# A two-stage attention and gated-recurrence kernel on eight cores: a new prologue, projections three slots ahead, row scores shifted by half a step

## The chip, the cores and the metric

One Trainium2 chip, all 8 of its cores. Every core runs the same program on its own data. The metric is the device time in microseconds (us) of the slowest core. The profile is one execution, read on core 1.

## What is computed

The reference is one transformer-like layer on x of shape 8 batches x 512 tokens x 128 channels, in fp32:

```
mod = silu(c) @ wmod                      -> sa, ca, ga, sb, cb, gb for each batch
h   = layernorm(x) * (1 + ca) + sa
q   = h @ W_dq.T @ W_uq.T  (16 heads of 8);  c_kv = h @ W_dkv.T  (64)
attn = causal softmax(q @ k_eff @ c_kv.T / sqrt(8));  y = attn @ c_kv @ v_eff
x   = x + gate(ga) * y
h   = layernorm(x) * (1 + cb) + sb
for each batch t = 0..7 (a scan):  c = sigmoid(...) * c + sigmoid(...) * tanh(...)
x   = x + gate(gb) * tanh(h @ wo.T + c_final @ uo.T + bo)
```

## The kernel before

Each core owns the 64 query tokens of every batch whose index is congruent to its number modulo 8 (`own`), and needs all 512 keys. The keys and queries are kept as a high and a low float32r part; three copies of 32 rows (high, low, high) are stacked on 96 partitions in `Kst` and `Qst`. Two further rows (`MAX_ROWS`) carry the negated row maximum as high and low parts, against rows of ones in `Kst`, so that the scores come out of TensorE with the maximum already subtracted.

Work for one batch b passes through these steps, each a small function inside `build`:

- VectorE takes the statistics (`stats1`), GpSimd the power -0.5 and the normalisation (`normalise`), TensorE transposes (`turn`), ScalarE applies scale and shift into `hT` (`modulate`).
- The projections: `keys`, `values` and `queries` on TensorE into the two banks of `psM`; ScalarE copies the high parts (`high_keys`, `high_queries`, `copy_values`), VectorE subtracts the low parts (`low_keys`, `low_queries`). The keys then go to `scratch` in DRAM (`keys_out`) and come back stacked by three transfers (`keys_in`); the queries are stacked by GpSimd (`stack_queries`).
- The row scores: eight items `row_scores(b, i)` on TensorE into the two halves of `psA`, each reduced to its maximum by VectorE (`reduce`, a masked add and max of 256 or 512 columns). Item i waits until item i-2 is reduced. `negate` makes the negated high and low parts, `turn_maxima` transposes them, `copy_maxima` copies them, and `maxima_in` sends them with one transfer into the last rows of `Qst`.
- The scores proper: five items `scores(b, i)` into the halves of `psB`, each followed by `exp` on ScalarE into `P`; then `weigh` multiplies with the values (64 matmuls into `psY`) and `copy_y` copies out.
- The second half of the layer, for groups of one or two batches (`GROUPS`): `turn_y`, `invert`, `scale`, `residual`, `norm_stats2`, `power2`, `norm_apply2`, `turn2`, `modulate2`, `gate_biases`, `gate_inputs`, and one `finish_gates` -> `gate_act` -> `update` per batch of the recurrence. `residual_gates` builds the two gates `gate[:, 0]` and `gate[:, 1]` once.

The order is written out by hand for each engine, by slots: `for s in SLOTS[:-1]: step(s)` and a `last_step`. Every engine executes its list strictly in order, and semaphores tie the lists together. Before the change slot s holds `scores(s)`, all eight `row_scores(s + 2)`, the projections of batch s + 4 and `weigh(s - 1)`; the slots are -4 to 7. Around the slots there are `keep_clock` matmuls on the constant `share`, whose results nobody reads. The second half of the layer for group k starts in slot 2k + 3 (`post_of`) and enters the gates one slot later (`gates_in`).

The lines of the profile that the text speaks of: L503 `reduce`, L477 and L481 `stats1`, L488 `low_keys`, L494 `low_queries`, L512 and L514 `negate`, L596 to L606 `split_biases`, L612 `first_rows`, L677 `set_state` (the scaling of six weight matrices by VectorE); L338 `modulate`, L378 `exp`, L386 `copy_maxima`; L755 all plain matmuls (to be told apart by their tiles), L765 `turn`, L812 `turn_maxima`, L865 `turn_y`, L873 `turn2`, L903 `gate_state`; L224 `keys_out`, L234 `keys_in`, L244 `maxima_in`, L248 the load of `X`.

## Time and profile before

| | us |
|---|---|
| median of 3 runs | 145.54 (145.23 to 145.58) |
| the profiled execution: its time | 145.92 |
| its span, first to last instruction, slowest core | 143.7 |
| spans of the eight cores | 141.2 to 143.7 |
| TensorE busy (matmul) | 120.6 (84% of the span) |
| VectorE busy | 89.8 (63%) |
| ScalarE busy | 56.1 (39%) |
| GpSimd busy | 47.8 (33%) |

The span is 2.2 us shorter than the time of the same execution; what lies around it is start and end of the program. Busy shares are an average over stages with different limits, so the stages have to be read one at a time. On TensorE the 86 `keep_clock` matmuls (12.7 us into `psY`, 12.1 us into `psM`) are part of the busy time and compute nothing that is read.

### The profile page before, as it was taken

Reading aid. Unit: us, or ns where it says so; the run is one execution under the profiler, and the core shown is the slowest. Engines: PE = TensorE matmul, PEld = TensorE weight load, DVE = VectorE, ACT = ScalarE, POOL = GpSimd, SP = SyncE. Lnnn points to the kernel's source line nnn. Section 1 sums busy time; section 2 is a strip of 40 time slices with the busy share of each in tenths; the row PEclk is TensorE's granted clock in tenths of the full one; section 3 lists DMA queues with packets and bytes.
Section 4 is the critical chain, followed back from the end, with each engine's and each line's share of the span. In section 5 each row is a group of like instructions: output and inputs, shape, how many; then the busy total and the mean of one; then the engine's idle time right before and its main releaser. Section 6 shows DMA issues by size and latency. Waiting matters only on the chain.

```text
span 143.7 us, 3271 instructions; the slowest of 8 cores (141.2 to 143.7 us)
## 1 busy us (share of the span) xinstructions
PE 120.6 (84%) x1210; PEld 95.1 (66%) x1210; DVE 89.8 (63%) x360; ACT 56.1 (39%) x120; POOL 47.8 (33%) x45
## 2 busy tenths in 40 slices
PE   7589896799697998989989965899996999995880
PEld 2156593777465685876876962798884889684750
DVE  6647439329797989959968759635876014665023
ACT  2101235153241665464465551235445465421111
POOL 8491643945829176364372005000001000111000
PEclk9999999779999999999999998579999999999555
DMA  3993058846796764538138308000000000000002
GB/s 101 215 318 116 2 178 222 281 137 140 218 213 188 175 193 153 115 146 193 33 146 215 143 14 219 3 5 0 2 7 0 7 0 7 0 0 0 5 0 73
DMA packets 8032, 15.03 MB, mean 105 GB/s; under 512 B 784, under 2 KB 1488, under 8 KB 8016
## 3 DMA queue, kind: packets, MB, share of 16 engines
q1 hardware_dynamic: 7440, 13.27, 32.5%
q10 hardware_dynamic: 576, 1.55, 4.3%
q8 instruction: 10, 0.16, 0.5%
q14 instruction: 6, 0.05, 0.1%
HBM read 10.30 MB, written 4.46 MB: 103 GB/s over the span
## 4 chain that ended last, share of the span: by engine, by line
PE 58%; DVE 25%; issue 5%; ACT 5%; DMA 5%; SPq 0%; DVEq 0%
PE psM L755 17%; PE psB L755 12%; PE psY L755 9%; PE psA L755 7%; DVE psA L503 7%; DMA W<-w 5%; PE psG L755 3%; PE psG L903 3%; DVE nmp L512 2%; DVE Qn L494 2%; PE psB L903 2%; DVE xn L612 2%; ACT Qn L360 2%; DVE bm L503 1%; PE psM L765 1%
## 5 line engine op out<-in xcount | busy, mean ns | idle before, releaser
L503 DVE CUSTOM_DVE_ANT_0 psA<-psA,causal_a 128x256 f32<-128x256 f32 x64 | 35.5, 569 | 12.8 <-PE psA L755 12.5
L378 ACT ACTIVATE P<-psB 128x512 f32<-128x512 f32 x40 | 23.8, 597 | 23.1 <-PE psB L755 22.9
L755 PE MATMUL psA<-Kst,Qst 96*128 96x256 f32 x64 | 25.4, 427 | 6.8 <-DVE bm L503 6.6
L755 PE MATMUL psB<-Qst,Kst 98*128 98x256 f32 (+3 forms) x128 | 24.2, 303 | 0.0
L755 PEld LDWEIGHTS psB<-Qst,Kst 98*128 98x128 f32 x128 | 18.5, 197 | 2.4 <-issue 1.2
L755 PEld LDWEIGHTS psA<-Kst,Qst 96*128 96x128 f32 x64 | 12.4, 197 | 10.4 <-DVE bm L503 9.7
L300 POOL TENSOR_TENSOR rstd<-varp,expo 128x1 f32<-128x1 f32 (+1 forms) x5 | 2.7, 544 | 49.6 <-DVE varp L555 49.6
L270 POOL TENSOR_TENSOR rstd<-varp,expo 128x4 f32<-128x4 f32 x8 | 8.1, 1012 | 27.3 <-DVE varp L484 27.3
L292 POOL TENSOR_TENSOR Qst<-Qn,W 96x1024 fp32r<-96x1024 f32 x8 | 15.1, 1890 | 4.4 <-PE psB L755 2.3
L755 PE MATMUL psY<-share 96*128 96x256 bf16 (+1 forms) x38 | 11.7, 383 | 1.0 <-POOL share L265 1.0
L755 PE MATMUL psY<-P,Va 128*32 128x32 f32 (+3 forms) x512 | 12.4, 248 | 0.0
L755 PE MATMUL psM<-share 96*128 96x192 bf16 (+1 forms) x48 | 12.1, 262 | 0.0
L755 PEld LDWEIGHTS psY<-P,Va 128*32 128x32 f32 x512 | 10.5, 117 | 1.7 <-issue 0.8
L755 PE MATMUL psB<-causal_b,ident_b 128*128 128x128 bf16 (+2 forms) x48 | 10.7, 250 | 0.0
L338 ACT ACTIVATE hT<-psM,modc 128x512 f32<-128x512 f32 x8 | 6.2, 777 | 11.5 <-PE psM L765 11.5
L755 PE MATMUL psM<-hT,WK 128*128 128x512 f32 x16 | 9.7, 693 | 1.1 <-ACT hT L338 1.1
L570 DVE SCALAR_TENSOR_TENSOR uu<-G,state 128x64 f32<-128x64 f32 x8 | 1.8, 224 | 14.2 <-ACT G L409 14.2
L755 PE MATMUL psM<-hT,WQ 128*96 128x64 f32 x64 | 9.4, 305 | 1.4 <-DVE Kn L488 1.4
L755 PEld LDWEIGHTS psM<-WV,hT 128*128 128x128 f32 x64 | 9.3, 209 | 1.8 <-issue 1.5
L494 DVE TENSOR_TENSOR Qn<-psM,Qn 32x256 fp32r<-32x256 f32 x8 | 3.4, 422 | 10.0 <-ACT Qn L360 10.0
L755 PEld LDWEIGHTS psM<-hT,WQ 128*96 128x96 f32 x64 | 8.1, 191 | 2.1 <-DVE Kn L488 2.1
L755 PE MATMUL psM<-WV,hT 128*128 128x128 f32 x64 | 9.3, 293 | 0.0
(125 smaller groups left out, 200.8 us busy)
## 6 DMA issues: line engine op xcount, KB each, us to landing
Kst<-scratch SPq DMA_DIRECT2D x24, 256.0 KB, 4.2
scratch<-Kn SPq DMA_DIRECT2D x8, 512.0 KB, 3.6
X<-xk SPq DMA_DIRECT2D x8, 256.0 KB, 4.5
W<-w ACTq DMA_DIRECT2D x1, 768.0 KB, 10.4
W<-w ACTq DMA_DIRECT2D x1, 384.0 KB, 6.1
XO<-xo SPq DMA_DIRECT2D x1, 256.0 KB, 4.7
out<-XO SPq DMA_DIRECT2D x2, 128.0 KB, 1.8
W<-w ACTq DMA_DIRECT2D x1, 199.0 KB, 4.7
```

Source lines behind the costliest of these rows:

```text
L270: pool.tensor_tensor(rstd[:, b % 2], varp[:, b % 2], expo[:, :], ALU.pow).then_inc(S["rstd1"], 1)
L292: pool.tensor_tensor(Qst[b % KBUF][0:STACK].rearrange("p g (j h q) -> p (g j) h q", j=NT, h=HG), q.unsqueeze(2).to_broadcast([STACK, n, HG ...
L300: pool.tensor_tensor(rstd2[p], varp2[p], expo[p, 0:1], ALU.pow).then_inc(S["rstd2_done"], 1)
L338: act.activation(hT[:, b % 2], psM[:, 0], ACT.Identity, bias=modc[:, 0, b:b + 1], scale=modc[:, 1, b:b + 1]).then_inc(S["h_done"], 1)
L360: act.activation(Qn[:, b % 2], psM[0:STACK, 1, 0:NG * TQ], ACT.Copy).then_inc(S["q_high"], 1)
L378: act.activation(P[b % 2][:, i], psB[:, (B_ITEMS * b + i) % 2], ACT.Exp, scale=SCALE)\
L494: dve.tensor_tensor(Qn[r, b % 2], psM[r, 1, 0:NG * TQ], Qn[r, b % 2].bitcast(f32), ALU.subtract)\
L503: dve.tensor_tensor_reduce(o, o, causal_a[:, 512 - n:512], 1.0, LOWEST, ALU.add, ALU.max, bm[:, b % 2, i:i + 1]).then_inc(S["a_reduced"], 1)
L512: dve.tensor_scalar(nmp[:, j, 0:A_ITEMS], bm[:, j], -1.0, None, ALU.mult).then_inc(S["nm_done"], 1)
L612: last = dve.tensor_scalar(xn[:, 0, t], X[:, 0, t], mv[:, 0, t, 0:1], rstd[:, 0, t:t + 1], ALU.subtract, ALU.mult)
L755: return pe.matmul(o, l, r, start=start, stop=stop)
L903: last = pe.matmul(gates_of(b)[:, j], w(name), state[:, :], start=False, stop=stop and j == 2, skip_group_check=second)
```

## The change

- Slots start at -1 instead of -4. What the first three slots did for batches 0 and 1 is written out as a prologue.
- In the prologue the keys of batch 0 do not go through DRAM: `stacked_keys(g)` multiplies with a stacked weight `WK3` (three copies side by side, as `WQ3` for the queries), one matmul of 512 columns for each of the 4 groups; ScalarE and VectorE write high and low parts straight into `Kst[0]` (`high_stacked`, `low_stacked`). The keys of batch 1 are stacked by twelve transfers inside on-chip memory (`stack_keys`), six issued by SP and six by ScalarE's queue. Batch 1 is normalised by ScalarE (`normalise_rows`, with a `row_shift` from VectorE).
- The projections run three slots ahead (s + 3), not four. Slot s holds `row_scores(s + 1, 4..7)` and `row_scores(s + 2, 0..3)`: the maxima of a batch are finished in the middle of the slot before its scores.
- The maxima: `negate` is gone. `bm` itself is transposed; ScalarE copies the high part, `low_maxima` on VectorE subtracts the low part, and the rows of `Kst` hold -1. Two transfers of one row each replace the one of two rows.
- Transfers: `W64` is first on ScalarE's queue; `wmod` comes in two parts; the large rest of the weights is issued by SP; two of the rows of `Kst` come by a transfer and not by a memset of GpSimd; the load of `X[s + 5]` is issued at the end of slot s on SP, behind `keys_in(s + 3)`.
- The residual gates are built in `psG` in slots 0 and 1. The second half of the layer starts one slot earlier (slot 2k + 2), and `last_step` is reordered.
- `keep_clock` uses all 128 rows of `share`; there are 9 + 6 in the prologue, none in slots -1 to 4, one of 256 columns in front of each item in slots 5 and 6 (192 before, from slot 4), and three of 256 and eight of 512 columns in the last step.

The diff, cut:

```diff
+        def stack_keys(e, b, groups):
+            for source, parts, done in ((0, (0, 2), "k_high"), (1, (1,), "k_low")):
+                e.wait_ge(S[done], b)
+                for g in groups:
+                    for part in parts:
+                        e.dma_start(Kst[b % KBUF][part * ROWS:(part + 1) * ROWS, g].bitcast(f32),
+                                    Kn[g * ROWS:(g + 1) * ROWS, b % 2, source].bitcast(f32))\
+                         .then_inc(k_in[b % KBUF], 16)
...
-        SLOTS = range(-4, B)
+        SLOTS = range(-1, B)
...
+            for b in range(4):
                 sp.dma_start(X[:, b], xk[b]).then_inc(x_in[b], 16)
+            c0, c1 = LOADS["w_rest"]
+            sp.dma_start(W[:, c0:c1], w128[:, c0:c1]).then_inc(S["w_rest"], 16)
...
-                sp.wait_ge(S["nm_copied"], b + 1)
-                if b >= KBUF:
-                    sp.wait_ge(S["b_ready"], B_ITEMS * (b - KBUF + 1))
-                dst = Qst[b % KBUF][STACK:STACK + MAX_ROWS].bitcast(f32)
-                sp.dma_start(dst.rearrange("p g c -> p (g c)"), nmT[:, b % 2]).then_inc(m_in[b % 2], 16)
+                for i, (part, done) in enumerate(((mxh, "mx_high"), (mxl, "mx_low"))):
+                    sp.wait_ge(S[done], b + 1)
+                    if i == 0 and b >= KBUF:
+                        sp.wait_ge(S["b_ready"], B_ITEMS * (b - KBUF + 1))
+                    dst = Qst[b % KBUF][STACK + i:STACK + i + 1].bitcast(f32)
+                    sp.dma_start(dst.rearrange("p g c -> p (g c)"), part[:, b % 2].bitcast(f32))\
+                        .then_inc(m_in[b % 2], 16)
...
+            stack_keys(sp, 1, range(0, NG // 2))
             for s in SLOTS:
-                if has(s + 7) and s + 7 >= 3:
-                    sp.dma_start(X[:, s + 7], xk[s + 7]).then_inc(x_in[s + 7], 16)
-                if s == -3:
-                    sp.dma_start(XO[:, :, :], xo).then_inc(S["xo_in"], 16)
+                if has(s + 3):
+                    keys_out(s + 3)
+                if has(s + 1):
+                    maxima_in(s + 1)
                 if has(s + 3):
                     keys_in(s + 3)
-                if has(s + 1):
-                    maxima_in(s + 1)
-                if has(s + 4):
-                    keys_out(s + 4)
+                if s == -1:
+                    sp.wait_ge(S["ones_rows"], 1)
+                    for i in range(2, KBUF):
+                        sp.dma_start(Kst[i][STACK:STACK + MAX_ROWS].bitcast(f32),
+                                     Kst[0][STACK:STACK + MAX_ROWS].bitcast(f32)).then_inc(S["ones_in"], 16)
+                if has(s + 5):
+                    sp.dma_start(X[:, s + 5], xk[s + 5]).then_inc(x_in[s + 5], 16)
...
             power(0)
-            pool.wait_ge(S["rstd1"], 1)
-            ones_rows(2, 4)
+            power(1)
+            stack_queries(0)
+            normalise(2)
             for s in SLOTS:
-                if has(s + 3):
-                    stack_queries(s + 3)
-                if has(s + 5):
-                    normalise(s + 5)
...
-            for name, (first, last) in zip(("w_a", "w_mod", "w_causal", "w_rest"), LOADS):
-                c0, c1 = AT[first][0], AT[last][1]
+            act.dma_start(W64[:, :], w64).then_inc(S["w64_in"], 16)
+            for name in ("w_a", "w_mod", "w_mod2", "w_causal"):
...
+            def normalise_rows():
...
+                for t in range(NT):
+                    last = act.activation(xn[:, 1, t], X[:, 1, t], ACT.Identity, bias=shift[:, t:t + 1],
+                                          scale=rstd[:, 1, t:t + 1])
+                last.then_inc(S["xn_act"], 1)
...
+            def high_stacked(g):
...
+                act.wait_ge(S["kd_made"], g + 1)
+                act.activation(Kst[0][0:STACK, g], kd_bank(g)[0:STACK], ACT.Copy).then_inc(S["kd_high"], 1)
...
+            act.wait_ge(S["set_mm"], 2)
+            act.activation(VE[:, :], psB[0:KVL, 1, C:2 * C], ACT.Copy).then_inc(S["set_values"], 1)
+            modulate(0)
+            high_queries(0)
+            act.wait_ge(S["set_mm"], 5)
+            act.activation(WV[:, :], psY_all[:, 0:C], ACT.Copy).then_inc(S["set_values"], 1)
+            normalise_rows()
+            high_stacked(0)
+            high_stacked(1)
+            copy_values(0)
+            high_stacked(2)
+            modulate(1)
+            high_stacked(3)
+            high_keys(1)
+            stack_keys(act, 1, range(NG // 2, NG))
+            copy_values(1)
+            high_queries(1)
...
+            def low_stacked(g):
+                r = slice(ROWS, 2 * ROWS)
+                dve.wait_ge(S["kd_high"], g + 1)
+                dve.tensor_tensor(Kst[0][r, g], kd_bank(g)[r], Kst[0][r, g].bitcast(f32), ALU.subtract)\
+                    .then_inc(S["kd_low"], 1)
...
+            def low_maxima(b):
+                dve.wait_ge(S["mx_high"], b + 1)
+                dve.tensor_tensor(mxl[:, b % 2], psM[0:A_ITEMS, 0, 0:128], mxh[:, b % 2].bitcast(f32), ALU.subtract)\
+                    .then_inc(S["mx_low"], 1)
...
+            low_stacked(0)
+            low_stacked(1)
+            stats1(2)
+            low_stacked(2)
+            reduce(0, 0)
+            reduce(0, 1)
+            low_stacked(3)
+            low_keys(1)
+            reduce(0, 2)
+            reduce(0, 3)
+            low_queries(1)
...
+                maxima(s + 1, 4, 6)
                 if gk is not None:
                     norm_apply2(gk)
-                if has(s + 5):
-                    stats1(s + 5)
-                maxima(2, 3)
                 if has(s + 4):
-                    low_keys(s + 4)
+                    stats1(s + 4)
+                if has(s + 3):
+                    low_keys(s + 3)
                 if k is not None and k > 0:
                     update(2 * k - 1)
-                maxima(3, 5)
-                if has(s + 4):
-                    low_queries(s + 4)
+                maxima(s + 1, 6, 8)
+                if s == -1:
+                    modulation(1)
+                    residual_gates()
+                low_maxima(s + 1)
+                maxima(s + 2, 0, 1)
                 if k is not None:
                     invert(k)
                     scale(k)
-                maxima(5, 6)
+                maxima(s + 2, 1, 2)
+                if has(s + 3):
+                    low_queries(s + 3)
                 if k is not None:
                     residual(k)
-                maxima(6, 7)
+                maxima(s + 2, 2, 3)
                 if k is not None:
                     norm_stats2(k)
-                maxima(7, 8)
-                if has(s + 2):
-                    negate(s + 2)
+                maxima(s + 2, 3, 4)
                 if gk is not None:
                     update(2 * gk)
...
-                if s == -1:
+                if s == 0:
                     set_state()
                 if 0 <= s < 3:
...
+            queries(0)
+            stacked_keys(0)
+            stacked_keys(1)
+            values(0)
+            stacked_keys(2)
+            turn(1)
+            row_scores(0, 0)
+            row_scores(0, 1)
+            keys(1)
+            stacked_keys(3)
+            row_scores(0, 2)
+            row_scores(0, 3)
+            values(1)
+            queries(1)
+            pe.wait_ge(S["w_mod2"], 16)
+            pe.wait_ge(S["mod_done"], 1)
+            modulations(2, 6)
...
                 scores_of(0)
-                A(0)
-                A(1)
-                if has(s + 1):
-                    turn_maxima(s + 1)
-                if has(s + 4):
...
-                            keep_clock_early(256)
-                    keys(s + 4)
...
                 scores_of(1)
                 if k is not None and k > 0:
                     finish_gates(2 * k - 1)
-                A(2)
-                values_of(0, NT)
+                A(s + 1, 6)
...
+                A(s + 1, 7)
+                scores_of(2)
                 if gk is not None:
                     turn2(gk)
-                scores_of(2)
-                A(3)
-                if has(s + 4):
-                    values(s + 4)
-                A(4)
+                turn_maxima(s + 1)
+                A(s + 2, 0)
+                scores_of(3)
+                if has(s + 3):
...
+                if has(s + 3):
+                    queries(s + 3)
+                if s in (0, 1):
+                    residual_gates(s)
+                A(s + 2, 2)
+                scores_of(4)
                 if gk is not None:
                     finish_gates(2 * gk)
...
-                A(7)
+                A(s + 2, 3)
...
                 gate_biases(3)
                 gate_inputs(3)
                 keep_clock_late(256)
-                finish_gates(5)
+                turn_y(4)
+                finish_gates(6)
+                for _ in range(4):
+                    keep_clock_late(512)
                 gate_biases(4)
                 output_inputs(2)
-                finish_gates(6)
                 gate_state(7, False)
+                for _ in range(4):
+                    keep_clock(psB[:, 1], 512)
```

The order of the instructions at the places that matter:

On SP's queue, before, the transfers of slots -1 (from `keys_out` on) and 0 (`nmT` are the transposed maxima):

```order
L224 DMA scratch<-Kn 128x2x512
L248 DMA X<-xk 128x512
L234 DMA Kst<-scratch 32x4x512 x3
L244 DMA Qst<-nmT 2x8x128
```

Now, slots -1 and 0 on the same queue:

```order
L250 DMA scratch<-Kn 128x2x512
L271 DMA Qst<-mxh 1x8x128
L271 DMA Qst<-mxl 1x8x128
L260 DMA Kst<-scratch 32x4x512 x3
L285 DMA Kst<-Kst 2x2048 x2
L288 DMA X<-xk 128x512
L250 DMA scratch<-Kn 128x2x512
L271 DMA Qst<-mxh 1x8x128
L271 DMA Qst<-mxl 1x8x128
L260 DMA Kst<-scratch 32x4x512 x3
```

The load of `X` stood in front of all transfers of a slot, seven batches ahead, and now stands behind those of the maxima and of the stacked keys, for the batch whose statistics are taken in the next slot.

On VectorE, the middle of the program, now (`Kn` the low keys, `stat` and `varp` the statistics, `mxl` the low maxima):

```order
L578 ISA bm 128x1
L538 BN_STATS stat<-X 128x6 x4
L542 BN_AGGR mv<-stat 128x2 x4
L545 TENSOR_SCALAR varp<-mv 128x4
L549 TENSOR_TENSOR Kn<-psM,Kn 128x512
L578 ISA psA,bm<-psA,causal_a 128x256
L578 ISA bm 128x1
L578 ISA psA,bm<-psA,causal_a 128x512
L578 ISA bm 128x1
L584 TENSOR_TENSOR mxl<-psM,mxh 8x128
```

The statistics stand in front of the low keys and of the last two reductions of a batch; behind these comes the low part of the maxima.

On TensorE, slot 1, before, from the row scores after the transposition of the maxima:

```order
L812 MATMUL psM<-W,nmp 16x128
L755 MATMUL psM<-hT,WK 128x512
L755 MATMUL psB<-Qst,Kst 128x256 x2
L755 MATMUL psB<-causal_b,ident_b 128x2x64
L755 MATMUL psA<-Kst,Qst 128x256
L755 MATMUL psY<-P,Va 32x128 x8
```

Now the same engine and slot, from the weighing with the values on:

```order
L834 MATMUL psA<-Kst,Qst 128x512
L834 MATMUL psB<-Qst,Kst 128x192 x2
L834 MATMUL psB<-Qst,Kst 128x128
L834 MATMUL psB<-causal_b,ident_b 128x3x64
L911 MATMUL psM<-W,bm 8x128
L834 MATMUL psA<-Kst,Qst 128x256
```

The transposition of the maxima (L812, now L911) stood behind the second item of a slot, when its maxima were an item old, and now stands directly behind the last item of its batch and one score item.

## Rows read from the trace of the kernel before

**Rows 1.** Timeline of TensorE: starts of slot 0, slot 4, last step (start, us, engine, line, operation)
```profile
46.24 0.60 PE L765 MATMUL psM<-W,xn 128*128 128x128 f32 x4
...
86.51 0.48 PE L755 MATMUL psB<-Qst,Kst 98*128 98x256 f32 x2
...
116.11 0.48 PE L755 MATMUL psB<-Qst,Kst 98*128 98x256 f32 x2
```

**Rows 2.** Timeline of the first 32 us, ScalarE's queue, TensorE, VectorE, ScalarE
```profile
0.73 1.85 ACTq L326 DMA_DIRECT2D W<-w  x4
...
7.18 1.22 PE L755 MATMUL psA<-W 64*128 64x128 f32 x4 [1.71 <-DMA W<-w]
...
8.72 2.49 DVE L612 TENSOR_SCALAR xn<-X,mv,rstd 128x128 f32<-128x128 f32 x4
...
13.34 0.78 ACT L338 ACTIVATE hT<-psM,modc 128x512 f32<-128x512 f32 x1 [2.83 <-PE psM L765]
...
14.17 2.07 PE L755 MATMUL psM<-hT,WK 128*128 128x512 f32 x2 [0.44 <-ACT hT L338]
...
31.13 1.12 PE L755 MATMUL psM<-hT,WK 128*128 128x512 f32 x2
```

**Rows 3.** Timeline of VectorE in slots 0 and 1
```profile
47.60 0.83 DVE L677 TENSOR_SCALAR W<-W 128x128 f32<-128x128 f32 x6
...
57.19 0.42 DVE L503 CUSTOM_DVE_ANT_0 psA<-psA,causal_a 128x256 f32<-128x256 f32 x1
...
58.18 0.86 DVE L477 BATCH_NORM_STATS2 stat<-X 128x6 f32<-128x128 f32 x4
...
59.91 0.69 DVE L488 TENSOR_TENSOR Kn<-psM,Kn 128x512 fp32r<-128x512 f32 x1
...
63.40 0.42 DVE L494 TENSOR_TENSOR Qn<-psM,Qn 32x256 fp32r<-32x256 f32 x1 [1.25 <-ACT Qn L360]
```

**Rows 4.** Timeline of TensorE in slot 1
```profile
58.44 1.32 PE L755 MATMUL psY<-P,Va 128*32 128x128 f32 x64
...
60.12 0.48 PE L755 MATMUL psA<-Kst,Qst 96*128 96x512 f32 x1
...
64.71 0.50 PE L755 MATMUL psA<-Kst,Qst 96*128 96x512 f32 x1 [0.64 <-DVE bm L503]
```

**Rows 5.** DMA issues (out<-in, queue, operation xcount, KB each, median us from issue to landing)
```profile
Kst<-scratch SPq DMA_DIRECT2D x24, 256.0 KB, 4.1
scratch<-Kn SPq DMA_DIRECT2D x8, 512.0 KB, 3.8
X<-xk SPq DMA_DIRECT2D x8, 256.0 KB, 4.5
W<-w ACTq DMA_DIRECT2D x1, 768.0 KB, 10.2
...
out<-XO SPq DMA_DIRECT2D x2, 128.0 KB, 1.8
W<-w ACTq DMA_DIRECT2D x1, 199.0 KB, 3.5
...
W<-w SPq DMA_DIRECT2D x1, 96.0 KB, 6.0
```

**Rows 6.** Timeline of SP's queue around slot 0
```profile
46.67 1.27 SPq L234 DMA_DIRECT2D Kst<-scratch  x3
48.40 0.63 SPq L244 DMA_DIRECT2D Qst<-nmT  x1
```

**Rows 7.** Windows (stretch, its us, busy us and count by engine, TensorE clock granted, DMA)
```profile
86.50:90.00 3.50, 1.90 (x9) 0.97 (x8) 3.40 (x9) 0.60 (x1) 2.35 (x2) 0.75 0.80 197
90.00:94.00 4.00, 3.65 (x71) 3.21 (x71) 2.00 (x9) 0.86 (x2) 0.06 (x1) 0.50 0.01 2
```

**Rows 8.** Chain of waits at the end (start us, us, engine, tile, line)
```profile
134.91 0.41 ACT h2T L401
...
135.37 1.56 PE psB L755 x6
```

388 lines of the change are left out of this document (199 added, 189 removed).

## The prediction, made before the changed kernel was run

> **What bounds the kernel now.** I read the table of cores first (all between 141.2 and 143.7 us, no die apart), then the timeline of TensorE to find where each slot begins. The reader is to see four stretches in [rows 1]: 46.2 us pass before slot 0, the first slot in which scores are computed; slots 0 to 3 take 40.3 us (10.1 each); slots 4 to 6 take 29.6; the last step and the output take 27.6 of the 143.7 us.
>
> The first stretch is latency, not work [rows 2]. `W64` has landed only at 7.18, the four normalising instructions of batch 0 take 2.49 us (GpSimd is filling rows of `Kst` beside them), the first `hT` comes at 14.12, and the keys of a batch take 2.07 us on TensorE until about 26 us and 1.12 afterwards: TensorE runs at the lower of its two levels (1.2 and 2.4 GHz) all that time, although the column of the granted clock does not show it.
>
> In slots 0 to 3 TensorE and VectorE pass the bound to and fro. VectorE waits 1.25 us for the copied queries in a slot [rows 3], and TensorE then 0.64 us for the reduction behind them [rows 4]. In slot 4 waits of this kind have let the clock fall: TensorE was busy 1.90 of 3.50 us, and the next 4 us were granted 0.50 [rows 7], where I price the loss at 2 us (half of a busy stretch of 3.65 us). The end is the recurrence, again at half rate: the last gate inputs take 1.56 us [rows 8] where the same six matmuls at full rate take 0.88.
>
> **The change, term by term.** I follow one chain from the start.
>
> *To the first h.* Nine `keep_clock` matmuls of 0.43 end at 4.9 us. `W64`, now first on its queue, is there (the first weights issued on that queue landed in 3.5 us before [rows 5]). The pair into `psA` costs 1.22 [rows 2], then four more `keep_clock`s, three small matmul steps of 0.7, 0.7 and 1.0, and a transposition of 1.1: 11.2. With `hT` at 0.78 it is ready at 12.0 instead of 14.12. The normalising instructions no longer meet GpSimd's fills and are not late.
>
> *To slot -1.* Queries (1.1), their copy and the copy of `WV` (0.7, which `stacked_keys` waits for), three stacked products and the values at 0.85 each, a transposition (0.6): 17.5. Two row scores, the h of batch 1, keys and the fourth stacked product: 20.3. Then the order of ScalarE counts: two copies of 0.6 end at 21.5, the low keys at 22.3, and the six transfers that ScalarE now issues cost 0.46 each (1.85 for four [rows 2]); four go before the low keys are there and two behind, until 24.2, and `copy_values(1)`, 0.85, stands behind them, with `turn(2)` waiting. Slot -1 begins at 25.1.
>
> *Slot -1* is VectorE's: low queries until 25.8, two reductions, the statistics, low keys and two more reductions make 30.8, the modulation and gate columns 1.9, the low maxima 0.2: 32.9. `values(2)` waits for these, since it overwrites the bank. The rest on TensorE is 3.0. **Slot 0 begins at 35.9**, 10.3 us earlier than before; but one more slot with projections follows.
>
> *Slots 0 to 4.* In each I take the moment when the last maximum of a batch is reduced, and add TensorE's second half: maxima, four items of row scores, two of scores, values, queries. The same items took 65.04 - 60.12 - 0.64 = 4.3 us before [rows 4]. From the start of the statistics to the last reduction VectorE needs 3.1: 59.91 + 0.69 - 58.18 holds statistics, a short reduction and the low keys (2.4), and a long reduction adds 0.65 [rows 3]. What the statistics wait for decides. `X` now stands last on SP's queue (its order is shown with the change): low keys, transfer out 3.8, issue of the stacked keys 1.27 [rows 6], of `X` 0.45, landing about 4.1 to 4.5 [rows 5]. That is a loop of 11.8 us from statistics to statistics, where the slots took 10.1. For slot 0 the low keys are ready at 29.4, out at 33.3, stacked keys issued until 34.8, two transfers of ones until 35.6, `X` at 36.05, landed at 40.1: 4.2 us into the slot. Slot 0 is 4.2 + 3.1 + 4.3 + 0.95 (one residual gate) = 12.6. In slot 1 VectorE has 0.8 left over, `set_state` and the first bias piece (0.83 [rows 3] for the six weights, 1.0 for the rest) and two reductions (1.0) before its statistics: 3.6 + 3.1 + 4.3 + 0.95 = 12.0. Slot 2: `X` at 3.8; 3.8 + 3.1 + 4.3 + 0.45 (`turn_y`) = 11.7. Slot 3: `X` at 4.4; 4.4 + 3.1 + 4.3 + 1.6 (gate inputs and one step of the recurrence) = 13.4. Slot 4 has no statistics; I take TensorE's own work, 8.7 before (9.8 without its waits), plus 1.7: 10.4. **Sum 60.1.** The weighing, 1.3 us [rows 4], lies beside the statistics and costs nothing; if these were early it would be the bound.
>
> *Slots 5 and 6* have no projections: 9.0 and 7.4, with wider `keep_clock`s at 0.1 each. Then the last step waits for the maxima of batch 7: copies 0.5, two issues of 0.63 [rows 6] and a landing that no row gives. Its ends are the 1.8 of the output and the 4.1 of the stacked keys [rows 5]; I take 2, near the output's, because both are alone on their queue and 4 KB move here. That leaves 1.3 uncovered. **17.7.** In slots 0 to 4 the same transfer has 3.5 us of cover.
>
> *The last step.* One group of the second half is already done. Five score items, two weighings and the interleaved gates end at 9.9 (8.8 before), but from there to the last `modulate2` I count 5.7 instead of 10.0, and from it to the end 8.8 less 1.3 for the full clock: 7.5 [rows 8]. **23.1** instead of 27.6.
>
> Sum: 35.9 + 60.1 + 17.7 + 23.1 = 136.8 us of span, 139.0 with the 2.2 around it, against 145.92 of the same execution: 6.9 less. The median of the runs is 145.54, 0.4 below the profiled one: **138.6 us**.
>
> The keys' rate in [rows 2] stays at the lower level through the first copies, and I keep that for the new start. The Trainium skill, "TensorE: Matmul & The Clock Gate", section "What's actually happening", says that the clock starts at the lower level and doubles once the engine has been kept busy; by that rule the unbroken stream of the new prologue would have it up before the first transposition, and the sum would be some 1.5 us less.
>
> **The rivals.** *The clock falls.* TensorE idles about 3 us in slot -1 and 3.9 in slot 0 before the maxima, with no `keep_clock` there. [Rows 7] shows what less than that did. Two drops at 2 us: 142.6. *Packing.* `X` lands in under 3 us, and VectorE catches up its extra pieces elsewhere: slot 0 loses 2.4, slot 2 0.5, the pieces 1.5: 134.2. For it speaks that the median of 4.5 includes the crowded first loads; against it that `X` queues behind 768 KB of keys. The Trainium skill's "DMA: Bandwidth & Descriptors", section "Anatomy of one DMA", gives 2 us plus bytes over 436 GB/s, an estimate of 2.6 us for these 256 KB, which would be this case. *The start is no earlier.* `W64` took 6.0 us on SP [rows 5] and may again: 3 us more, 141.6. *Slower.* The loop over SP's queue: if `X` lands in 8 us (768 KB took 10.2 at the start [rows 5]), slots 0 to 3 each grow by 3.5, and the kernel takes 152.6. The point from which it is slower than before is 1.7 us more per slot, a landing of 6.2. Nothing in the middle of the profile is that late. That the change does nothing is excluded by the order of the instructions.
>
> **How the numbers follow.** The forecast has 0.43, the fallen clock 0.22, packing 0.22, the late start 0.06, the loop 0.05; 0.02 is left for a sum of mishaps that cancels the gain. About 0.3% is what a measurement of this kernel can tell from no change. Faster is 0.93, the same 0.02, slower 0.05. The range takes in packing with 1 us below it and the fallen clock with 1.4 above: 133.2 to 144.0.
>
> **What would show it.** Right: slot 0 begins near 36; statistics of batches 4 to 7 released by the transfer of `X` 4 us into their slots; TensorE waiting 2 to 4 us for the transposition of the maxima; last step near 23. Wrong: statistics that start without a wait (packing); a granted clock of 0.5 between 28 and 45 us (the fallen clock); a first `hT` after 14 us; a last step above 25 us. A time above 144 would say that the loop or a wait that I have not seen runs through every slot.

## The result, and the profile after

The changed kernel takes 162.68 us (median of 4 runs, 161.78 to 163.20) against 145.56 us of the kernel before on the same chip: 1.117 times as long, 95% interval 1.112 to 1.123. I had forecast 138.6 us, between 133.2 and 144.0. Ratios here and below leave out runs in which one half of the chip was slower than the other. The profiled execution of the changed kernel took 162.78 us.

The table of cores, of the changed kernel (before, the cores spanned 141.2 to 143.7 us at a mean clock of 0.89 to 0.94):

```profile
core 4: 157.1 us, clock 0.849
core 5: 159.3 us, clock 0.824
core 6: 161.1 us, clock 0.821
```

All eight cores take longer. The granted clock is the first thing to see. It has two levels, 1.00 and 0.50, so a mean c means that 2(1 - c) of the span stood at the lower one: 58 us of core 6's, against 21 us of the slowest core's before (0.926 of 143.7). That 21 is too low. In its first stretch the kernel before has 1.00 in the column of the clock, which is the third from the end (windows of the kernel before, 16 to 20 us):

```profile
16.00:20.00 4.00, 4.00 (x23) 3.90 (x21) 0.86 (x2) 1.72 (x4) 2.09 (x3) 1.00 0.37 123
```

Yet the keys of a batch take 2.07 us until about 26 us and 1.12 afterwards [rows 2]. By these durations some 19 us more, from 7.2 to 26, ran at half rate, about 40 us in all. The changed kernel has some 18 us more than that, not the 37 that the column alone gives.

The timeline of TensorE, of the changed kernel (start, us, engine, line, operation; in brackets the idle time ahead of it and what ended it). The rows of line 849 begin slots -1 to 4, and the last two slot 5 and the last step; [rows 1] has their like of before:

```profile
7.73 0.69 PE L834 MATMUL psB<-W 128*64 128x128 f32 x2 [2.01 <-DMA W<-w]
...
16.14 3.70 PE L834 MATMUL psB<-hT,WK 128*96 128x512 f32 x4 [0.72 <-ACT WV L462]
...
31.90 1.09 PE L849 MATMUL psM<-W,xn 128*128 128x128 f32 x4 [1.85 <-ACT Va L417]
...
38.39 0.38 PE L911 MATMUL psM<-W,bm 128*8 128x128 f32 x1 [1.82 <-DVE bm L578]
...
39.93 2.05 PE L834 MATMUL psM<-WV,hT 128*128 128x128 f32 x8 [0.89 <-DVE mxl L584]
...
44.17 1.05 PE L849 MATMUL psM<-W,xn 128*128 128x128 f32 x4
...
51.39 0.27 PE L911 MATMUL psM<-W,bm 128*8 128x128 f32 x1 [3.07 <-DVE bm L578]
...
58.20 0.60 PE L849 MATMUL psM<-W,xn 128*128 128x128 f32 x4
...
71.74 0.60 PE L849 MATMUL psM<-W,xn 128*128 128x128 f32 x4
...
84.70 0.60 PE L849 MATMUL psM<-W,xn 128*128 128x128 f32 x4
...
87.12 0.50 PE L834 MATMUL psA<-Kst,Qst 96*128 96x512 f32 x1 [0.83 <-DVE bm L578]
...
90.51 0.58 PE L834 MATMUL psA<-Kst,Qst 96*128 96x256 f32 x1 [1.72 <-DVE bm L578]
91.02 2.36 PE L834 MATMUL psY<-P,Va 128*32 128x128 f32 x64
...
103.05 0.60 PE L849 MATMUL psM<-W,xn 128*128 128x128 f32 x4
...
114.25 0.47 PE L834 MATMUL psB<-Qst,Kst 98*128 98x256 f32 x2
...
134.62 0.47 PE L834 MATMUL psB<-Qst,Kst 98*128 98x256 f32 x2 [0.78 <-DMA Qst<-mxl]
```

Against the sum of the prediction, in us of core 6's span:

| | forecast | changed kernel |
|---|---|---|
| start of slot -1 | 25.1 | 31.9 |
| start of slot 0 | 35.9 | 44.2 |
| slots 0 to 4 | 60.1 | 70.1 |
| slots 5 and 6 | 17.7 | 20.4 |
| last step and output | 23.1 | 26.5 |
| span | 136.8 | 161.1 |

Each term is over, the start by 8.3 and the slots by 10.0. The windows of the same kernel (stretch, its us, busy us and count of TensorE's products, its weight loads, VectorE, ScalarE and GpSimd, then the granted clock and the DMA share and rate), for the prologue, slot -1 and slots 1 to 3:

```profile
7.90:21.40 13.50, 12.78 (x42) 8.11 (x43) 9.07 (x34) 4.33 (x11) 2.95 (x2) 0.50 0.32 102
31.00:44.20 13.20, 9.37 (x32) 6.76 (x33) 7.24 (x32) 3.78 (x9) 4.95 (x4) 0.52 0.36 102
58.20:71.70 13.50, 12.00 (x134) 9.89 (x133) 8.68 (x38) 6.49 (x14) 4.92 (x5) 0.87 0.52 147
71.70:84.70 13.00, 11.49 (x122) 9.63 (x121) 8.66 (x33) 5.95 (x13) 3.75 (x4) 0.87 0.39 110
84.70:103.00 18.30, 15.15 (x134) 12.81 (x133) 11.76 (x38) 6.99 (x16) 6.12 (x6) 0.72 0.33 92
```

Read with the timeline: the stretches at 0.5 begin in or behind the bracketed waits. TensorE waits 2.01 us for `w_a` and then works from 7.9 to 21.4 at half rate, with hardly a gap; it waits 1.85 for ScalarE and is at half rate through slot -1; it waits 1.2 to 3.1 us for the reduction ahead of `turn_maxima` (line 911) in slots 0 to 2. The values take 2.05 us at half rate. The half rate of the prologue is nothing new against the kernel before; against the forecast it is, since that priced the prologue at the full rate from the queries on.

Two more causes of waits, of the changed kernel. ScalarE's timeline, with its queue: the first `hT`, and what stands ahead of slot -1:

```profile
12.11 0.78 ACT L375 ACTIVATE hT<-psM,modc 128x512 f32<-128x512 f32 x1 [3.38 <-PE psM L849]
...
27.10 3.81 ACTq L190 DMA_DIRECT2D Kst<-Kn  x6
31.01 0.37 ACT L416 ACTIVATE Va<-psM,W 128x128 f32<-128x128 f32 x1 [3.94 <-issue]
```

The six transfers of `stack_keys` cost it 0.64 us each, where four weight loads had cost 0.46 each [rows 2]; SP was issuing its own six at the same time, but that need not be the reason: SP's single transfer of the maxima had cost 0.63 [rows 6], with no other queue issuing beside it. And VectorE's and GpSimd's timelines at the start of slot 3:

```profile
87.10 2.34 DVE L672 TENSOR_TENSOR bias_rest<-bias_rest,bias_parts 32x512 f32<-32x512 f32 x1
...
89.92 0.43 DVE L578 CUSTOM_DVE_ANT_0 psA<-psA,causal_a 128x256 f32<-128x256 f32 x1
...
87.00 1.89 POOL L325 TENSOR_TENSOR Qst<-Qn,W 96x1024 fp32r<-96x1024 f32 x1
```

A piece of the bias runs beside the stacking of the queries, the reduction comes late, TensorE waits 1.72 us, and the weighing behind it takes 2.36 us where it took 1.32 [rows 4].

### The profile page after: what moved, and what is told of

The parts are those of the page before. It is cut to its first block, busy times and chain, and to the rows that moved or that the text cites. A ratio compares the mean times of both kernels' runs of the same rounds, so it can differ in the third digit from the quotient of the medians.

```text
span 161.1 us, 3234 instructions; the slowest of 8 cores (157.1 to 161.1 us)
## 1 busy us (share of the span) xinstructions
PE 130.4 (81%) x1182; PEld 101.8 (63%) x1182; DVE 93.0 (58%) x357; ACT 59.8 (37%) x127; POOL 42.4 (26%) x41
## 4 chain that ended last, share of the span: by engine, by line
PE 52%; DVE 23%; DMA 7%; issue 5%; ACT 5%; ACTq 3%; SPq 2%; POOL 0%; DVEq 0%
PE psM L834 17%; PE psB L834 9%; PE psY L834 7%; DVE psA L578 7%; PE psA L834 6%; DMA W<-w 4%; PE psG L834 4%; DMA X<-xk 3%; PE psG L1002 3%; ACTq L190 2%; PE psM L849 2%; DVE Kn L549 2%; DVE stat L538 1%; DVE bias_rest L672 1%; PE psM L911 1%
## 5 line engine op out<-in xcount | busy, mean ns | idle before, releaser
L834 PE MATMUL psA<-Kst,Qst 96*128 96x256 f32 x64 | 30.3, 494 | 4.2 <-DVE bm L578 3.9
L834 PEld LDWEIGHTS psA<-Kst,Qst 96*128 96x128 f32 x64 | 14.0, 224 | 8.2 <-DVE bm L578 5.8
L834 PE MATMUL psM<-share 128*128 128x256 bf16 (+1 forms) x48 | 15.6, 386 | 1.0 <-POOL share L299 1.0
L834 PE MATMUL psM<-WV,hT 128*128 128x128 f32 x64 | 14.3, 396 | 2.0 <-DVE mxl L584 2.0
L834 PEld LDWEIGHTS psM<-WV,hT 128*128 128x128 f32 x64 | 12.9, 294 | 4.1 <-issue 4.1
L834 PEld LDWEIGHTS psY<-P,Va 128*32 128x32 f32 x512 | 12.6, 132 | 1.2 <-issue 0.4
L834 PEld LDWEIGHTS psM<-hT,WQ 128*96 128x96 f32 x64 | 10.0, 228 | 2.2 <-issue 1.4
L834 PE MATMUL psB<-causal_b,ident_b 128*128 128x128 bf16 (+2 forms) x48 | 10.9, 255 | 0.0
L911 PE MATMUL psM<-W,bm 128*8 128x128 f32 x8 | 2.4, 299 | 8.3 <-DVE bm L578 8.3
L834 PEld LDWEIGHTS psM<-share 128*128 128x128 bf16 x48 | 5.4, 116 | 5.4 <-issue 3.4
L416 ACT ACTIVATE Va<-psM,W 128x128 f32<-128x128 f32 x8 | 2.9, 368 | 15.4 <-PE psM L834 11.5
```

The source lines that it names most:

```text
L416: act.activation(Va[b % VBUF][:, 0, :, 0:ONES_AT], v[:, 0], ACT.Copy, scale=w("live"))
L834: return pe.matmul(o, l, r, start=start, stop=stop)
L911: pe.transpose(psM[0:A_ITEMS, 0, 0:128], bm[:, b % 2], ident).then_inc(S["mx_turned"], 1)
```

## The experiments

Theory A: the clock. TensorE's new waits let it fall in nearly every slot, and half-rate work is most of the loss. Theory B: the waits themselves are the loss (VectorE's order, `X` last on SP, ScalarE's transfers), and the clock falls where nothing needs it. A filler is a product like those of `keep_clock`: nobody reads it. Each ratio is the kernel's time over that of the kernel before, run on the same chip within the same comparison, with its 95% interval; the changed kernel stands at 1.117.

**Fillers.** The first two pieces stand behind the `W64` products and ahead of slot -1 (`f_pro` has these alone), the last two in slots -1 to 4 (`f_slots` alone); `f_both` has all.

```diff
-            keep_clock_early(512)
+            for _ in range(6):
+                keep_clock_early(512)
...
             modulations(2, 6)
+            pe.wait_ge(S["kd_low"], 2)
+            for _ in range(4):
+                keep_clock(psB[:, 1], 512)
...
+                if has(s + 3):
+                    pe.wait_ge(S["h_done"], s + 4)
+                    for _ in range(4):
+                        keep_clock(psM[:, 0], 512)
                 turn_maxima(s + 1)
                 A(s + 2, 0)
                 scores_of(3)
+                if has(s + 3):
+                    pe.wait_ge(S["k_low"], s + 3)
+                    keep_clock(psM[:, 1], 512)
```

> The changed kernel with short TensorE fillers (bf16 products that nobody reads) in its idle stretches: five more behind the first W64 products, four ahead of slot -1, and in slots -1 to 4 four ahead of the transposition of the row maxima and one ahead of the values. Nothing useful is added or moved. Theory A (the clock: about 57 us of the changed execution stand at the half clock against 18 before, and half-rate TensorE work is most of what was lost): the half-rate stretches at 8 to 21, 31 to 45 and in slots 0 to 3 mostly go, 147 to 153 us. Theory B (the waits on VectorE and on ScalarE's transfers are the loss, and the clock falls while nothing on the path needs it): 160 to 164 us.

> Only the fillers ahead of slot 0: five more behind the first W64 products, four ahead of slot -1. Theory A: the half rate from 8 to 21 us goes, slot -1 begins 1 to 3 us earlier than at 31.9 (ScalarE's six transfers still hold it), and the half rate from 31 goes until the idle ahead of the maxima at 36.6; 157 to 160 us. Theory B: 161 to 164 us.

> Only the fillers in slots -1 to 4. Theory A: slots 0 to 3 shorten by 1 to 2 us each, slot 3 least (its idle is elsewhere); 153 to 158 us. Theory B: 160 to 164 us, as VectorE's reductions come no earlier.

Measured: `f_both` 157.04 us, 1.072 (1.068 to 1.075); `f_pro` 159.71, 1.089 (1.083 to 1.094); `f_slots` 160.77, 1.094 (1.089 to 1.099). `f_pro` lies in A's range, `f_slots` in B's, and `f_both` between the two. In `f_both` the cores' mean clocks are 0.90 to 0.96, against 0.82 to 0.85 in the changed kernel, and 4.6 of the 11.7% come back. Both theories are part of it: the fillers give back 40%, less than A wanted. They do not hold the clock everywhere: from 8 to 22 us cores 1 and 5 still stood at 0.76 and 0.63, and core 1 is the slowest of the eight. So 4.6% is what these fillers give, not all that the clock costs. What is left shows in `f_both` in slot 0 (VectorE, then TensorE):

```profile
46.42 0.87 DVE L538 BATCH_NORM_STATS2 stat<-X 128x6 f32<-128x128 f32 x4 [2.93 <-DMA X<-xk]
...
49.61 0.38 PE L911 MATMUL psM<-W,bm 128*8 128x128 f32 x1 [4.09 <-DVE bm L578]
```

On this core the fillers gained 3.9 us to the start of slot 0 (40.3 for 44.2), and 0.7 us is left of them at the start of slot 1: VectorE waits 2.93 us for `X` of batch 4, and TensorE 4.09 for the reduction. Slot 3 still takes 17.9 us there.

**Statistics behind the reductions** (`order`), with no filler.

```diff
-                if has(s + 4):
-                    stats1(s + 4)
                 if has(s + 3):
                     low_keys(s + 3)
...
                 maxima(s + 2, 0, 1)
+                if has(s + 4):
+                    stats1(s + 4)
```

> The changed kernel with VectorE's statistics of batch s+4 (1.4 us) moved from ahead of the last two reductions to behind the first reduction of the next batch; no filler. If VectorE's order makes TensorE's idle ahead of the maxima (1.2 to 3.1 us in slots -1 to 2), that idle shrinks by 1.2 us or more a slot, the clock falls in fewer slots, and the time is 152 to 158 us. If the idle is set by something else (the order of TensorE's own work, or POOL's normalisation that now ends later and holds the next transposition of rows), it is 160 to 165 us.

Measured: 160.79 us, 1.092 (1.085 to 1.099), in the range of the second expectation. The idle ahead of the maxima shrinks, as the first had it, to 1.36 us in slot 0 and 0.47 in slots 1 and 2, but a new wait for GpSimd's `xn` (up to 1.05 us) stands at the start of slots, as the second had it.

**Batch 1's keys by scratch** (`keys1`).

```diff
-            stack_keys(sp, 1, range(0, NG // 2))
+            keys_out(1)
+            keys_in(1)
...
-            stack_keys(act, 1, range(NG // 2, NG))
```

The counts of the semaphores follow.

> The changed kernel with batch 1's keys stacked as the other batches' are (one transfer to scratch, three back, all on SP's queue) in place of the twelve direct ones on SP and ScalarE. If ScalarE's 3.81 us of issuing holds the values and queries of batch 1 and with them slot -1: slot -1 begins at 28.5 to 30.5 (31.9 before), TensorE's first row scores of batch 1 still find their keys, 158 to 161.5 us. If the two-step path lands too late (8 us behind 27.9, against the scores at about 36): the row scores of batch 1 wait for a transfer instead and the time is 162 to 165 us.

Measured: 160.52 us, 1.097 (1.088 to 1.106), and slot -1 begins at 30.16. ScalarE's issuing did hold it; but the row scores of batch 1 then wait 0.98 us for `Kst`.

**X first on SP's queue** (`xearly`).

```diff
             for s in SLOTS:
+                if has(s + 5):
+                    sp.dma_start(X[:, s + 5], xk[s + 5]).then_inc(x_in[s + 5], 16)
                 if has(s + 3):
                     keys_out(s + 3)
...
-                if has(s + 5):
-                    sp.dma_start(X[:, s + 5], xk[s + 5]).then_inc(x_in[s + 5], 16)
```

> The changed kernel with X's load of batch s+5 issued first on SP's queue in each slot in place of last. My prediction priced a loop over SP's queue at 0.5 to 1 us a slot in slots 0 to 4. If that loop exists: the statistics in slot 0 start about 1.1 us earlier, and slots 1 to 3 shorten too, 157 to 160 us. If only slot 0 waits for X, as the changed profile shows: 161 to 162.5 us (one slot, 1 to 1.5 us).

Measured: 160.98 us, 1.103 (1.094 to 1.112). Slot 0 shrinks from 14.0 to 12.8 us, slots 1 and 2 stay at 13.5 and 12.8. The loop over SP's queue, on which my slots rested, does not bind in this kernel, whose slots are longer than the loop; only slot 0 waits for `X`.

**VectorE's pieces in its idle time** (`bias`), taken from the end of the slot.

```diff
                 maxima(s + 2, 0, 1)
+                if s == 0:
+                    set_state()
+                if 0 <= s < 3:
+                    split_biases(s)
...
-                if s == 0:
-                    set_state()
-                if 0 <= s < 3:
-                    split_biases(s)
```

> The changed kernel with VectorE's halving of the gate weights (slot 0) and the three bias pieces (slots 0 to 2) moved from the end of the slot to behind the first reduction of the next batch, where VectorE idles 1.2 to 2.7 us. If the 2.34 us of the last piece is a collision with POOL's stacking of the queries, which runs at the slot's bound: that piece takes 0.4 to 0.7 us, TensorE's two waits (0.8 and 1.7 us) and the fall of the clock behind them go, slot 3 shortens by 3 to 6 us, 157 to 160 us. If the piece is slow by itself: it still takes over 1.5 us, 161 to 163.5 us.

Measured: 154.96 us, 1.051 (1.042 to 1.060), the largest of the single edits and more than I expected. In `bias` the piece takes (VectorE's timeline):

```profile
77.43 0.81 DVE L672 TENSOR_TENSOR bias_rest<-bias_rest,bias_parts 32x512 f32<-32x512 f32 x1
```

The windows of slots 1, 2 and 3 (the same columns as above):

```profile
58.80:70.07 11.27, 10.50 (x134) 8.54 (x133) 9.08 (x31) 6.53 (x14) 4.84 (x5) 1.00 0.44 140
70.07:80.87 10.80, 9.71 (x123) 8.09 (x121) 8.68 (x32) 5.93 (x13) 3.82 (x4) 1.00 0.45 128
80.87:94.13 13.26, 11.02 (x135) 9.29 (x134) 9.20 (x36) 7.17 (x16) 6.17 (x6) 1.00 0.49 141
```

Slots 1 to 3 take 11.3, 10.8 and 13.3 us in place of 13.5, 13.0 and 18.4, at full clock, with not one filler added. At the slot's bound the pieces stood ahead of the reductions, so every one of them lengthened the wait that drops the clock; 1.6 us of pieces ahead of slot 2's reductions (72.55 to 74.14 in the changed kernel) cost that slot 2.2 us, part of it by the clock.

With the slots this short the loop over SP's queue shows after all. VectorE's timeline of `bias`, the statistics of slots 1 and 2:

```profile
61.35 0.88 DVE L538 BATCH_NORM_STATS2 stat<-X 128x6 f32<-128x128 f32 x4 [0.22 <-DMA X<-xk]
...
72.93 0.87 DVE L538 BATCH_NORM_STATS2 stat<-X 128x6 f32<-128x128 f32 x4 [0.56 <-DMA X<-xk]
```

Both wait for `X`, and they are 11.6 us apart, where the prediction's loop was 11.8. It costs little: with `X` first as well (`bias_x`, below) slots 1 and 2 take 11.1 and 10.4 us.

**All six** (`six`): the fillers, `order`, `keys1`, `xearly` and `bias`.

> All six edits together on the changed kernel: the fillers ahead of slot 0 and in the slots, the statistics behind the reductions, batch 1's keys by scratch, X first on SP's queue, the bias pieces in VectorE's idle time. If the time lost lies in these places (clock, slot 0's X, slot 3's piece, ScalarE's transfers), most of the 17 us come back: 143 to 149 us, and TensorE idles under 0.5 us ahead of the maxima. If the order of steps itself costs more (the transposition of the maxima between the halves of a slot), 150 to 156 us.

Measured: 157.48 us, 1.076 (1.068 to 1.083), slower than `bias` alone and outside both expectations. TensorE's timeline of `six` says why:

```profile
38.56 0.58 PE L832 MATMUL psA<-Kst,Qst 96*128 96x256 f32 x1 [2.93 <-DMA Kst<-scratch]
...
58.52 1.12 PE L847 MATMUL psM<-W,xn 128*128 128x128 f32 x4 [1.96 <-POOL xn L316]
...
73.14 0.66 PE L847 MATMUL psM<-W,xn 128*128 128x128 f32 x4 [1.89 <-POOL xn L316]
```

Once the other waits are gone, late statistics hold GpSimd's normalisation by 1.6 to 2.0 us a slot, and the path by scratch lands the keys too late.

**Four edits** (`c_four`: `f_both`, `xearly`, `bias`), **statistics half a slot and the loads of `X` a slot earlier** (`c_prev`, otherwise as `c_four`; the loads are not in the cut) and, on top of that, **nine of the twelve key transfers on SP** (`c_prev93`, the last four lines).

```diff
+                if s == -1:
+                    stats1(3)
-                if has(s + 4):
-                    stats1(s + 4)
...
                 maxima(s + 2, 0, 1)
+                if has(s + 5):
+                    stats1(s + 5)
...
-            stack_keys(sp, 1, range(0, NG // 2))
+            stack_keys(sp, 1, range(0, NG - 1))
-            stack_keys(act, 1, range(NG // 2, NG))
+            stack_keys(act, 1, range(NG - 1, NG))
```

> The changed kernel with four edits: both sets of fillers, X first on SP's queue, the bias pieces in VectorE's idle time; the statistics and batch 1's keys stay as the change has them. The run of six edits made TensorE wait 1.6 to 2.0 us for POOL's normalised rows at each slot's start, which the changed kernel never did. If moving the statistics back by half a slot caused it: those waits are gone and the time is 145 to 150 us. If the fillers delay TensorE's own work instead (83 of them, 24 us busy): 152 to 157 us.

> As c_four, but the statistics of a batch stand half a slot earlier than in the change (behind the first reduction, in VectorE's idle time), and X's loads one slot earlier. If the idle ahead of the maxima is VectorE's queue (statistics 1.4 us, low keys 0.7, two reductions): that idle goes below 0.5 us in every slot, and this is 1 to 6 us faster than c_four: 141 to 147 us. If TensorE's own work fills the slot: same as c_four within 1 us.

> As c_prev, with nine of batch 1's twelve key transfers on SP and three on ScalarE, in place of six each. If ScalarE's issuing sets the start of slot -1: 1 to 2 us faster than c_prev, at 140 to 145 us. If SP's queue then lands the keys late: a wait for Kst of 1 to 3 us ahead of the row scores of batch 1, and no gain.

Measured: `c_four` 148.82 us, 1.009 (0.996 to 1.022): the waits for `xn` are gone, and so is nearly all of the loss. `c_prev` 151.43, 1.031 (1.023 to 1.040): the idle ahead of the maxima is 0.48 us at most from slot 0 on, and slots 1 and 2 take 11.4 us, slot 1 as in `c_four`, so the expected gain did not come; why it is slower than `c_four` stays open. `c_prev93` 148.68, 1.014 (1.004 to 1.025): on core 1 slot -1 begins at 26.12 in place of 27.76, as expected of a shorter queue on ScalarE, where my forecast had 25.1; the time lies above the 140 to 145 us expected.

**No fillers in the kernel before** (`before_bare`) takes `keep_clock_early(256)` out of slots -4 to -1.

> The kernel before without its fillers in slots -4 to -1 (about 35 bf16 products that nobody reads); the opening ones and those from slot 4 on stay. If the clock of the old order rests on them: it falls in two or more of these slots, 148 to 153 us. If the old order keeps TensorE busy enough by its real work: 143 to 146.5 us.

Measured: 148.70 us, 1.014 (1.007 to 1.021). So the fillers in slots -4 to -1, which the change dropped, were worth 2 us to the old order, whose waits in those slots are 1.5 us at most.

**What the clock is worth once the waits are gone** (`bias_x`: `bias` and `xearly`), and **how few fillers do**. `lean0` is `c_prev93` without the fillers in the slots; `lean1` has one ahead of the maxima (four in slot -1); `lean1w` also holds back three loads:

```diff
             for b in range(4):
+                if b == 2:
+                    sp.wait_ge(S["w_a"], 16)
                 sp.dma_start(X[:, b], xk[b]).then_inc(x_in[b], 16)
```

> The changed kernel with two edits and no filler: the bias pieces in VectorE's idle time and X first on SP's queue. c_four has the fillers on top and measured 1.009 times the kernel before. If the clock is a cause of its own: this stays at 151 to 155 us, 1.03 to 1.06 times the kernel before, with half-rate stretches in the prologue, slot -1 and slot 0. If removing the waits also keeps the clock up: 147 to 150 us.

> c_prev93 without the fillers inside the slots (those ahead of slot -1 stay); the statistics stand half a slot early, so little idle should be left ahead of the maxima. If the slots are bound by TensorE's own work plus 1 us of fillers: slots 1, 2 and 4 take 10.2 to 10.7 in place of 11.4 us and the time is 143 to 146.5 us. If the idle comes back and the clock falls: 149 to 154 us.

> As lean0, with one filler of 512 columns ahead of the maxima in slots 0 to 4 and four in slot -1. If a short filler is enough to hold the clock: 143 to 146 us, and slots 0 to 4 at full clock. If the clock falls all the same: 148 to 152 us.

> As lean1, with X of batches 2 and 3 and the 768 KB of w_rest issued only once w_a has landed. If these transfers delay w_a (6.4 us in the changed kernel): w_a lands by 6 us, the idle behind the first products goes on every core, the first hT comes 0.5 to 1.5 us earlier, and the time is 1 to 3 us below lean1. If X of batch 2 then comes too late for its statistics at about 21 us: no gain, or up to 2 us lost.

Measured: `bias_x` 152.65 us, 1.038 (1.023 to 1.052); with the fillers on top it was 1.009, so the clock is a cause of its own, worth some 4 us. `lean0` 150.18 us against 146.67, 1.024 by the medians, without an interval; as its second expectation had it, the clock fell again on part of the cores (0.89 to 0.96). The fillers' own time is not what is left, as slot 1 takes 11.1 us without them and 11.1 to 11.4 with them, not the 10.2 to 10.7 that I expected. `lean1` 148.38, 1.014 (1.004 to 1.024), at clocks of 0.91 to 0.97: one filler is not enough for every core. `lean1w` 147.47 (6 runs, 143.91 to 149.96), 1.005 by the medians of all runs and 0.988 (0.978 to 0.999) by the ratio as above, which leaves out three of the six; whether it is faster than the kernel before is therefore not shown. The table of cores of `lean1w` explains the spread:

```profile
core 2: 138.6 us, clock 0.972
core 3: 144.2 us, clock 0.911
core 4: 139.7 us, clock 0.965
core 5: 147.0 us, clock 0.884
```

Same program, 8.4 us apart, each lower clock a longer span, and the time is that of the slowest of eight.

**Fillers where some cores still fell** (`final`), and the same favour for the kernel before (`before_fill`: fillers ahead of its own waits in slots -4 to -1, 3 to 6 and in its last 12 us).

```diff
+                if s == 3:
+                    pe.wait_ge(S["q_low"], s + 3)
+                    for _ in range(3):
+                        keep_clock(psM[:, 1], 512)
+                if s == 5:
+                    keep_clock_late(512)
                 A(s + 1, 5)
...
+                if s == -1:
+                    pe.wait_ge(S["k_low"], s + 3)
+                    for _ in range(3):
+                        keep_clock(psM[:, 1], 512)
                 if has(s + 3):
                     values(s + 3)
...
                 scores(b, 0)
+                keep_clock_late(512)
+                keep_clock_late(512)
                 turn2(2)
...
-                keep_clock_late(256)
+                for _ in range(3):
+                    keep_clock_late(512)
                 finish_gates(5)
```

> lean1w with fillers also where some of its cores still lose the clock: three ahead of slot -1's values, three ahead of the second row scores of slot 3, one in slot 5, two and three at the last step's two waits of 0.8 us. If the remaining spread of the cores is the clock's: all cores come to 138 to 143 us of span and the time to 141 to 144.5 us, 0.965 to 0.985 times the kernel before. If the fillers stand on the path: 145 to 148 us.

> The kernel before with fillers ahead of its own waits that precede a fall: two ahead of the eighth row scores in slots -4 to -1, three in slots 3 and 4, two ahead of the transposition of the maxima from slot 4 on, two and three in the last 12 us. If the clock costs it 2 to 4 us (11 us at half rate in the profiled execution): 142 to 145 us. If its falls lie off the path: 145.5 to 147.5 us.

Measured: `final` 141.27 us (6 runs, 139.73 to 142.46), 0.963 (0.953 to 0.972); cores 135.7 to 138.6 us at clocks of 0.957 to 0.996. `before_fill` 145.53 us, 0.994 (0.990 to 0.998). So the new order, with all these edits (fillers, the bias pieces, the statistics and `X` earlier, nine transfers on SP, three loads held back), is 3% ahead of the old one with fillers. That compares a mended new order with an old one to which only fillers were added; what the old order would gain from a search as long is not shown. `final`'s slowest core, TensorE's timeline (starts of slots -1, 0, 1 and 4, slot 5, last step):

```profile
24.80 0.60 PE L854 MATMUL psM<-W,xn 128*128 128x128 f32 x4
...
34.44 0.60 PE L854 MATMUL psM<-W,xn 128*128 128x128 f32 x4
...
46.88 0.60 PE L854 MATMUL psM<-W,xn 128*128 128x128 f32 x4
...
82.34 0.60 PE L854 MATMUL psM<-W,xn 128*128 128x128 f32 x4
...
93.53 0.47 PE L839 MATMUL psB<-Qst,Kst 98*128 98x256 f32 x2
...
112.38 0.47 PE L839 MATMUL psB<-Qst,Kst 98*128 98x256 f32 x2 [0.78 <-ACT P L427]
```

That is 34.4 to slot 0, 59.1 for slots 0 to 4, 18.9 for slots 5 and 6, 26.2 for the last step.

## Why the prediction was wrong

**The step that failed** is the one that left the clock out of the sum, together with a term that stood at nothing: VectorE's pieces at the slot ends, for which TensorE waits in slots 2 and 3. I wrote that TensorE idles about 3 us in slot -1 and 3.9 in slot 0 "with no `keep_clock` there", had a row in which less than that dropped it, and made it a rival with a chance of 0.22 and two drops at 2 us. The waits came (1.8, 3.1, 1.2, 1.2 us in slots -1 to 2), and the clock fell in the prologue, in slots -1 to 3, in slot 5 and in the last step. The size was wrong too: two falls at 2 us, where the lower level held for 58 us, some 18 more than before. Of the 11.7%, fillers alone give back 4.6, moving the pieces alone 6.6 (part of it again by the clock, as the waits that drop it go), and the four-edit version 10.8.

Point by point:

- *To the first h*: 12.9 us on core 6 for 12.0, and 14.12 before. The wait for `w_a` on the way, 2.0 us, was not in the sum. The steps around it were shorter than priced, so that it made the first `hT` only 0.9 us late, but 13.5 us at half rate stand behind it.
- *To slot -1*: wrong by 6.8 us. Two terms: the first two stacked products took 3.70 us at half rate where I had 0.85 each, a price that no row gives and that is below even the full rate (1.93 us for two, on core 1 of `c_four`); and ScalarE's six transfers took 3.8 us where I had 2.8. Core 1 of `c_four` kept the clock, issued its six in 3.72 us and began slot -1 at 27.4, so that about 4.5 of the 6.8 us are the clock. With three transfers on ScalarE it began at 26.1 (`c_prev93`, same core) and 24.8 (`final`). I had written that I keep the lower level through the first copies, but the sum has the full rate from the queries on. The rule of the Trainium skill that I weighed there ("TensorE: Matmul & The Clock Gate", "What's actually happening") did hold for the start: the clock rose with the opening stream, as the products into `psA` show (0.71 us at 4.69, where they had taken 1.22 [rows 2]), and core 6 then lost it at 7.9, so that the 1.5 us it promised did not come.
- *Slot -1*: 12.3 us for 10.8, at half rate; 9.6 in `final`.
- *Slots 0 to 4*: the wait of slot 0 for `X` came 4.0 us into the slot (forecast 4.2). The loop did not bind: in slots 1 to 3, of 13 to 18 us, the statistics start without a wait, and `xearly` moved only slot 0. It is real (11.6 us in `bias`), but it was not the longest path. That my sum of 60.1 is within 1 us of `final`'s 59.1 is luck: there `X` comes a slot earlier, and the waits left on TensorE, 1.15 us at most, are for VectorE.
- *VectorE's pieces at the slot ends*: I counted `set_state` and the bias piece in slot 1 at their own duration, and gave slots 2 and 3 nothing for theirs. They stand ahead of the reductions for which TensorE waits. One edit shows it to be the largest single cost, 6.6%.
- *Slots 5 and 6*: 20.4 for 17.7; one more fall in slot 5 (the weighing took 2.36 us), and with the clock held still 18.9.
- *The last step*: mis-sized, 26.5 and even in `final` 26.2, for 23.1. To the end of the last weighing I had 9.9 us and it took 11.9, with two waits of 0.83 us for VectorE and one half-rate weighing. In `final`, with that weighing at full rate, it took 10.9; the 13.2 us that I had from there to the end were 14.6, and 15.3 in `final`, whose last products ran at half rate again.
- *The rivals*: the fallen clock was the right mechanism, priced at 4 us; fillers alone give back 6.7 (4.6% of 145.6). My slower case, `X` landing late in every slot, did not occur: it landed in 4.9 us and held one slot. That is not the 2.6 us of the estimate either: the Trainium skill, "DMA: Bandwidth & Descriptors", section "Anatomy of one DMA", states its formula for transfers that GpSimd issues, and SP issues these. As packing had it, the statistics of slots 1 to 3 started without a wait, but the slots were no shorter for it.

## What to carry over

A product that nobody reads is not idle weight: before removing fillers, list the waits that the new order puts into TensorE's stream, and put what follows them at half rate into the main sum, not into a rival. Read a change of order by what stands ahead of the instruction that TensorE waits for; 1.6 us of unrelated work there cost 2.2 us, and could stand in idle time half a slot later. And fix one wait at a time with the others in view: two edits that each gained 2% alone (`order`, `keys1`) are among the six that together are slower than one.

## What the hardware showed that I had not expected

The same instruction of VectorE, two inputs in SBUF, took 0.68 us in the kernel before and in `c_four`, 0.81 in `bias`, and 2.34 in the changed kernel, started 0.1 us behind GpSimd's stacking, and ended 0.55 us behind the end of that one (89.44 against 88.89). The Trainium skill, "SBUF — State Buffer", section "Who interferes with whom", says that a VectorE instruction with two inputs in SBUF contends with a GpSimd instruction that reads SBUF, and that the order of issue decides which of the two is blocked; the trace agrees, as GpSimd's took its usual 1.89 us.

The clock differs from core to core of one program. In `bias` core 7 waited 0.82 us for `w_a` and did its stacked products in 1.93 us, core 1 waited 2.11 and took 3.70; in `lean1w` the spans go from 138.6 to 147.0 us. A kernel whose clock some cores keep and others lose is timed by its unluckiest core, so its time also moves more: 4% between the runs of `lean1w`, 2% between those of `final`.

What a transfer costs its issuer differs with the transfer: 0.40 to 0.43 us for one of `X` on SP in the changed kernel, 0.63 to 0.66 for one row of the maxima there from slot 0 on, with no other queue issuing, and 0.61 to 0.85 for one of the direct key transfers (3 in 1.83 us on ScalarE in `c_prev93`, 6 in 3.81 in the changed kernel, 6 in 5.09 on core 7 of `c_four`). What makes the last differ from run to run is not shown.
